# Row attention on one core: input loads and output stores cut into quarters of 32 partitions

## The diff under test

Each load of an image and each store of an image becomes four transfers of 32 partitions (128 KB each). In a step they are issued as four pairs (one quarter of a load, one quarter of a store), and each pair stands behind a wait for a moment of another image. The waits stand whether or not there is still an image to load. The counts of the semaphores go from 16 to 64 for a buffer.

```
+                for q in range(QUADS):
+                    load_part(n, q)
+
+            def load_part(n, q):
+                if not real(n):
+                    return
+                part = slice(q * ROW, (q + 1) * ROW)
                 wait(sp, xT_ready, done(n - XB, 2))
-                sp.dma_start(x_tok[:, n % XB].rearrange("p j c -> p (j c)"), x_v[n]).then_inc(x_loaded[n % XB], 16)
+                sp.dma_start(x_tok[part, n % XB].rearrange("p j c -> p (j c)"),
+                             x_v[n][part]).then_inc(x_loaded[n % XB], 16)
...
+            def store_part(n, q):
+                if not real(n):
+                    return
+                part = slice(q * ROW, (q + 1) * ROW)
                 sp.wait_ge(res_ready, done(n, 2))
-                sp.dma_start(out_v[n], res[:, n % RB].rearrange("p j c -> p (j c)")).then_inc(stored[n % RB], 16)
+                sp.dma_start(out_v[n][part],
+                             res[part, n % RB].rearrange("p j c -> p (j c)")).then_inc(stored[n % RB], 16)
...
             for i in STEPS:
                 place(i - 1)
-                store(i - 5)
-                if i >= 0:
-                    load(i + XB)
+
+                for q, (semaphore, count) in enumerate((
+                        (Xlo_ready, done(min(i + 2, IMAGES - 1), 2, 0)), (Vlo_ready, done(min(i + 1, IMAGES - 1), 2, 0)),
+                        (Xlo_ready, done(min(i + 2, IMAGES - 1), 2, 1)), (res_ready, done(min(i - 3, IMAGES - 1), 2, 0)))):
+                    if i >= 0:
+                        wait(sp, semaphore, count)
+                        load_part(i + XB, q)
+                    store_part(i - 5, q)
...
-                wait(act, stored[n % RB], n // RB * 16)
+                wait(act, stored[n % RB], n // RB * QUADS * 16)
...
-                    pe.wait_ge(x_loaded[n % XB], (n // XB + 1) * 16)
+                    pe.wait_ge(x_loaded[n % XB], (n // XB + 1) * QUADS * 16)
```

More of the change, by code:

```diff
@@ L200, in place @@
                                  packed[part, n % PC]).then_inc(PT_placed[n % PB], 16)
-            def store(n):
+            def store_part(n, q):
                 if not real(n):
                     return
+                part = slice(q * ROW, (q + 1) * ROW)
                 sp.wait_ge(res_ready, done(n, 2))
-                sp.dma_start(out_v[n], res[:, n % RB].rearrange("p j c -> p (j c)")).then_inc(stored[n % RB], 16)
+                sp.dma_start(out_v[n][part],
+                             res[part, n % RB].rearrange("p j c -> p (j c)")).then_inc(stored[n % RB], 16)
             load(0)
@@ L214, in _ @@
                 place(i - 1)
-                store(i - 5)
-                if i >= 0:
-                    load(i + XB)
+                for q, (semaphore, count) in enumerate((
[5 more added lines that the diff above has]
+                    store_part(i - 5, q)
             for n in range(RB):
-                sp.wait_ge(stored[n], 16 * len(range(n, IMAGES, RB)))
+                sp.wait_ge(stored[n], QUADS * 16 * len(range(n, IMAGES, RB)))
         @block.gpsimd
```

## The program it belongs to

```
g = _gn(x)                          # 32 groups of 4 channels, statistics over the image
q = g @ wq + bq;  k = g @ wk + bk;  v = g @ wv + bv
attn = softmax(einsum('bhwc,bhvc->bhwv', k, q), axis=-1)
out  = einsum('bhwv,bhvc->bhwc', attn, v)
return x + out * g
```

## Where the time went without the edit

| | |
|---|---|
| three runs, us | 251.52, 251.6, 250.83; median 251.52 |
| profiled execution, us | 250.38, of which span 248.6 |
| busy share of the span: PE, DVE, ACT, POOL | 93%, 84%, 83%, 87% |
| chain that ended last | PE 79%, DVE 7%, POOL 4%, issue 4%, DMA 3% |
| granted TensorE clock, mean | 0.993 |
| DMA | 38.40 MB, mean 154 GB/s |
| median issue to landing, us | load 4.2, store 3.1, one placement 2.2 |

### Profiler output for the unedited kernel

How to read it: one execution, slowest core, us unless ns; L and a number is a source line. 1 busy time by engine, 2 the same in 40 slices (tenths; PEclk the granted TensorE clock), 3 DMA queues, 4 the chain that set the end, 5 groups by cost and what they waited for, 6 DMA issues and landing times.

```text
span 248.6 us, 11122 instructions
## 1 busy us (share of the span) xinstructions
PE 230.5 (93%) x4375; PEld 194.9 (78%) x4375; DVE 207.7 (84%) x473; ACT 206.3 (83%) x355; POOL 215.4 (87%) x364
## 2 busy tenths in 40 slices
PE   8757889999999999999999999999999999999782
PEld 4335668788888888788988888887898888888672
DVE  1737789998899899888999999998899999987890
ACT  2427998798999999889999999998989999998533
POOL 7155788999999999998999999999889999999572
PEclk9899999999999999999999999999999999999999
DMA  3840014333556654545566646464556554333564
GB/s 116 320 187 3 4 21 112 109 105 102 186 187 189 191 148 151 172 142 182 185 192 190 190 145 188 137 191 138 186 183 190 179 176 136 108 111 108 165 256 196
DMA packets 42627, 38.40 MB, mean 154 GB/s; under 512 B 34000, under 2 KB 34384, under 8 KB 42576
## 3 DMA queue, kind: packets, MB, share of 16 engines
q1 hardware_dynamic: 41856, 37.50, 47.8%
q10 hardware_dynamic: 720, 0.20, 0.3%
HBM read 16.97 MB, written 16.78 MB: 136 GB/s over the span
## 4 chain that ended last, share of the span: by engine, by line
PE 79%; DVE 7%; POOL 4%; issue 4%; DMA 3%; SPq 1%; ACT 1%; ACTq 0%; DVEq 0%; POOLq 0%
PE xT_ps L455 10%; PE vr_ps L547 10%; PE s_ps L510 8%; PE to_ps L477 6%; PE to_ps L531 5%; PE to_ps L480 5%; PE to_ps L533 5%; PE to_ps L532 5%; PE vr_ps L497 5%; PE vr_ps L499 5%; PE vr_ps L498 5%; PE to_ps L478 5%; DVE records L616 3%; PE stat_ps L463 3%; DMA probT<-packed 3%
## 5 line engine op out<-in xcount | busy, mean ns | idle before, releaser
L277 POOL TENSOR_TENSOR X_lo<-X,X_hi 128x512 f16<-128x512 f32 x64 | 74.2, 1159 | 1.7 <-ACT X_hi L361 1.7
L616 DVE BATCH_NORM_STATS2 records<-xT_ps 128x6 f32<-128x512 f32 x64 | 44.3, 695 | 17.4 <-PE xT_ps L455 15.2
L311 POOL TENSOR_SCALAR resT<-u,o_scale,mean_var 128x512 f32<-128x512 f32 x64 | 50.1, 784 | 4.5 <-DVE u L707 1.8
L381 ACT ACTIVATE V_hi<-vr_ps 128x512 f16<-128x512 f32 x64 | 38.9, 608 | 13.9 <-PE vr_ps L499 13.6
L372 ACT ACTIVATE t<-to_ps,h_col,t_scale 128x512 f32<-128x512 f32 x64 | 49.2, 777 | 0.0
L707 DVE SCALAR_TENSOR_TENSOR u<-to_ps,o_shift,X 128x512 f32<-128x512 f32 x64 | 46.6, 732 | 2.7 <-PE to_ps L533 1.6
L531 PE MATMUL to_ps<-probT,V_hi 128*128 128x128 f16 x256 | 46.7, 219 | 0.9 <-DMA probT<-packed 0.4
L533 PE MATMUL to_ps<-probT,V_lo 128*128 128x128 f16 x256 | 46.5, 218 | 0.0
L532 PE MATMUL to_ps<-probT,V_hi 128*128 128x128 f16 x256 | 46.5, 218 | 0.0
L499 PE MATMUL vr_ps<-w_hi,X_lo 128*128 128x128 f16 x256 | 46.2, 219 | 0.0
L498 PE MATMUL vr_ps<-w_lo,X_hi 128*128 128x128 f16 x256 | 46.1, 219 | 0.0
(11 more groups left out here) (78 smaller groups left out, 492.8 us busy)
## 6 DMA issues: line engine op xcount, KB each, us to landing
x_tok<-in_x SPq DMA_DIRECT2D x32, 512.0 KB, 4.2
out_x<-res SPq DMA_DIRECT2D x32, 512.0 KB, 3.1
probT<-packed SPq DMA_DIRECT2D x120, 32.0 KB, 2.2
w_in<-in_L_conv_wq ACTq DMA_DIRECT2D x1, 64.0 KB, 3.7
w_in<-in_L_conv_wk ACTq DMA_DIRECT2D x1, 64.0 KB, 3.5
w_in<-in_L_conv_wv ACTq DMA_DIRECT2D x1, 64.0 KB, 2.9
b_in<-in_L_conv_bk ACTq DMA_DIRECT2D x1, 0.5 KB, 3.2
b_in<-in_L_conv_bv ACTq DMA_DIRECT2D x1, 0.5 KB, 2.8
```

Of the source, the lines that this page charges most:

```text
L277: nc.gpsimd.tensor_tensor(X_lo[:, n % HB, half(h)], X[:, n % XB, half(h)], X_hi[:, n % HB, half(h)], ALU.subtract).then_inc(Xlo_ready, 1)
L311: nc.gpsimd.tensor_scalar(by_row[:, rows], u[:, n % UB, half(h)].rearrange("p (h j q) -> p h j q", j=TILES, h=ROWS // 2), o_scale[:], mean ...
L616: nc.vector.bn_stats(records[:, n % XB, 6 * h:6 * h + 6], xT_ps[:, half(h)]).then_inc(bn_done, 1)
```

## On the chip

Change in run time: +6.7%.

The kernel after took 269.97 us (median of 4 runs, 267.12 to 272.6) against 251.49 us; the ratio is 1.0672, with a 95% interval from 1.0617 to 1.0726. The forecast of 253.0 us had the sign right, but the time lies outside its range of 250 to 258 us. Some executions fall into a slower state of the chip, and ratios and intervals leave these out (here the two above 270 us), so a ratio is not the quotient of the two medians. The profiled execution took 267.12 us, of which the span is 265.4 us.

What follows compares the result with a forecast made beforehand. TensorE was taken to bound the steady part, with room in SyncE's queue. From 251.5 us, 1.5 for the end plus 0.5 for the first load minus 0.5 gave 253.0 us, range 250.0 to 258.0.

Steps and rivals of the forecast that it cites:

- TensorE sets the pace in the steady part: Steady part: TensorE busy 39.09 of 40 us, about 4 us idle from 37 to 220 us; expected unchanged to 1 us better.
- If each costs between 0.15 and 0.45 us: SyncE's queue in one step: eight small transfers take 1.2 to 3.6 us and end before the next placement.
- Only the last pair really moves, by about a microsecond: SyncE's queue in a step: three of four moments are past or nearly so once the placement is issued; the last pair moves.
- The end loses 1.5 us and the start 0.5 us: Ends of the kernel: nine quarters leave from about 244.7 us, costing 1.5 us; three more first-load issues add about 0.5 us.
- The fast rival: Whole kernel: smaller pieces let placements through sooner, TensorE's idle time goes, the end overlaps better; 249.5 us, no own chance given.
- The slow rival: Transfers: those touching only 32 partitions may run at a lower rate and make placements late; 260 us, no own chance given.

## Review

### Why the prediction was wrong

The main cause is the time that SyncE needs to issue transfers. The cut makes twelve issues of a step out of six. On average of the steady steps they take 6.8 us, and with 0.04 to 0.1 us between each the queue is full, at 7.6 us a step. The placement that the output product needs stands in the same queue and starts late, and TensorE waits for it: 12.7 us in the matmuls, against 0.4 us before. The kernel before, paced by TensorE, took 6.94 us a step on average and 6.76 us in the step that I read (122.22 to 128.98 us). Six small transfers of 16 KB a step, added to the kernel with whole loads and stores, brought 277.14 us from 250.63; taking three of the four placements out of the changed kernel (three quarters of the attention weights are then left out) brought it back to 253.76 us.

**TensorE sets the pace in the steady part, so there is little to win there.** Right for the kernel before (39.09 of 40 us busy), but after the change it holds no longer: TensorE is busy 36.87 of 40 us from 100 to 140 us and waits 12.7 us in the matmuls that need the placement.

**"If each costs between 0.15 and 0.45 us ... the issues take 1.2 to 3.6 us and still end before the next placement."** This is the step that failed; the wrong forecast followed from it. The term is SyncE's time for eight quarters, and it was sized too small. I laid it around the shortest whole store, 0.33 us, where the same row has a median of 0.60, and added a lower end of 0.15 us that no row bore out. An issue hardly shrinks with the piece. That of a whole load of 512 KB took 0.43 us and that of its quarter 0.37. A whole store took 0.60 us directly behind a placement, but 0.42 behind a quarter of a load, and its quarter takes 0.42 too (medians). With the longer issues in it, the mean is 0.46 us for a quarter load and 0.50 us for a quarter store, and with the gaps eight of them take about 4.4 us. The placement was too small as well: I took one of 2.56 us, but the next had 3.28, and the mean is 3.0. So the sum is 3.0 + 4.4 = 7.4 us, close to the 7.6 us that the trace shows. Compared with 6.76 us it would have told a loss of about 0.6 us in each of some 30 steps. Even the upper end of my own range did not fit once the longer placement was counted: 3.28 + 3.6 is 6.88 us without any gap, over the step of 6.76 us.

**"Only the last pair really moves, by about a microsecond"; the moments hold nothing up.** The moments are the waits for other images that stand ahead of the pairs of quarters. Right that they aren't the cause: without them the quarters took 266.7 us, and the four waits put into the kernel before gave 251.57 us. That the last pair moves by a microsecond was a picture of a queue with room; in the full queue each pair starts when the one before it has been issued.

**The end loses 1.5 us and the start 0.5 us.** The forecast was that the wait for the first half of the last result holds nine quarters back, which then go out one by one. This was right for the end, and its size was half: draining takes 3.0 us longer (14.0 to 17.0 us), and 2.0 of these go when the waits are taken out. The nine quarters went out 0.47 us apart, where I had 0.35. The start is larger at first, with the first output product at 39.0 us instead of 37.6, but only 0.8 us of it is left at 60 us.

**The fast rival, smaller pieces that let the placements through sooner, 249.5 us.** There was hardly anything of this kind to win in the steady part. Between 60 and 212 us the only wait of TensorE's matmuls in the kernel before is this one (total in us, number, longest); "issue" is time in which the profile shows nothing that the engine waits for:

```profile
PE s_ps L510 <- issue: 1.7, 4, 0.5
```

**The slow rival, transfers on 32 partitions at a lower rate, 260 us.** The outcome lay nearer to that price than to mine, but the mechanism was another. The DMA engines do spend more time on the same bytes (146 us against 119 us each), yet a quarter lands sooner than a whole (3.0 against 4.2 us for loads), and a placement takes 2.4 us to land against 2.2 us. With only the loads in quarters, half of the bytes, the kernel took 253.31 us with no loss in the steady step (6.86 us against 6.94).

The Trainium skill, "DMA: Bandwidth & Descriptors", section "Issuing engines are not separate DMA queues", says that the time on the sequencer to initiate a DMA is "usually small relative to the DMA itself". For one transfer the trace agrees, at 0.37 us of issue and 3.0 us to landing; but landings overlap and issues on one queue don't, and the sum of twelve issues is what bounds the step here. The same page, section "Rules for kernel authors", advises to coalesce many small transfers into one large one; the issue of 0.42 us for 16 KB beside 0.43 us for 512 KB agrees.

What stays open: with only the loads in quarters the timed ratio is 1.0079 (1.0038 to 1.0121), though its profiled span is 249.1 us against 248.6. About 1 us of the loss lies in a longer drain (15.0 us against 14.0); where the rest lies one trace can't show.

### What to carry to other kernels

Before a transfer is cut, add up the queue that issues it: the number of issues in a step times the mean issue of the nearest form, gaps and the other transfers of the queue included, against the length of the step. Cutting the load and the store in four made their issues 3.4 times as long in all (1.1 to 3.8 us a step, by the means), and the first to suffer is what stands behind them in the same queue, here a placement that TensorE waited for. Idle time of a queue ahead of an urgent transfer is the room that a cut may use, and here it was 2.6 us a step.

### What the runs showed of the hardware that I had not expected

The issue of a load hardly depends on its bytes: 0.422 us for 16 KB on 32 partitions, 0.371 us for 128 KB on 32 partitions, 0.431 us for 512 KB on 128 partitions (medians). It depends more on what stands ahead of it: in the changed kernel a quarter of a load took 0.54 us directly behind a placement and 0.37 us elsewhere (medians from 60 to 212 us). A placement of 32 KB, in pieces of 128 bytes, took 0.61 us. In both kernels about one issue in a step takes 0.3 to 1.2 us longer than its like, as the placements of 3.28 us beside 2.56 us show. What it waits for there stays open.

Each transfer that the cut adds brings 16 packets: queue q1 carried 44,928 packets against 41,856, which is 3,072 more for 192 more transfers.
